# Second network of a two-network graph kernel: x turned by VectorE block transposes, variance from sums and squares

### What does this kernel compute?

```python
x = _layernorm(x + _L0_gnn_ref(x, adj, ...), axis=-1)      # first network, not touched
x = _layernorm(x + _L1_gnn_ref(x, adj, ...), axis=-1)      # second network

def layer(h, params):                                      # twice, h is (128 graphs, 64 nodes, 384)
    wl, b_l, ws, b_s, wr, b_r, g, beta = params
    u = jnp.einsum('bid,bjd->bij', h, h) / temper
    a = jax.nn.softmax(u, axis=-1)
    delta = a * adjacency_matrix
    attn = delta / (jnp.sum(delta, axis=-1, keepdims=True) + 1e-10)
    hl = h @ wl.T + b_l
    hs = h @ ws.T + b_s
    hr = h @ wr.T + b_r
    diag_a = jnp.diagonal(attn, axis1=1, axis2=2)
    ctx = (jnp.einsum('bij,bjd->bid', attn * upper, hl) + diag_a[..., None] * hs
           + jnp.einsum('bij,bjd->bid', attn * lower, hr))
    mean = ctx.mean(-1, keepdims=True)
    var = ctx.var(-1, keepdims=True)
    o = (ctx - mean) / jnp.sqrt(var + LN_EPS) * g + beta
    return (jax.nn.relu(o), None)
```

### What does the change do?

All of it lies in the second network. The transposes of layer 0's input leave TensorE (but for the very first group's): four DMAs load the group as 32x32 blocks, placed so that a block transpose on VectorE (`turn_x`) gives the rows turned to columns in SBUF; ScalarE and now GpSimd split it (`split_x`). The three jobs T of layer 0 leave the turn of banks. The batch-norm statistics of the context are replaced: VectorE's context instruction also accumulates its sum, ScalarE squares the deviations and accumulates them (`deviations`), and VectorE forms the variance (`variance`) and the centred value (`centre`) at the start of the following body. Some of the orders change: GpSimd takes `diagonal` at the end of a body instead of its start, and VectorE's residual stands behind `mask_exp`, its last tile behind the last biases.

```diff
-            order += [] if last and k == INST - 1 else head
+            order += head if nl else []
             order += rows[3][1:]
             order += [("C", l, g, t) for t in range(GT)]
         return order
 
-    HEAD = [("T", 0, 0, c) for c in range(KC)]
-    jobs = Plan(plan(False), plan(True), HEAD, skips=[("C", l, 0, 0) for l in range(LAYERS)])
+    jobs = Plan(plan(), plan(), [], skips=[("C", 0, 0, 0), ("C", 1, 1, 0)])
...
-        XT = sb("xt", [P, GT, D])
+        XB = sb("xb", [P, KC, GT * P])
+        XT = [sb(f"xt{g}", [P, KC, GT * P]) for g in range(PAIR)]
...
+        xbg = x.rearrange("(g r i) (c q j) -> g q i c r j", r=GT * P // BLOCK, i=BLOCK, q=P // BLOCK, j=BLOCK)
+        XB_DMAS = P // BLOCK
...
-            def load_xt(step, g):
-                sp.dma_start(XT[:, :, :], xg[step * PAIR + g]).then_inc(xt_in, 16)
+            def load_xb(step, g):
+
+                for q in range(XB_DMAS):
+                    rows = XB[q * BLOCK:(q + 1) * BLOCK, :, :].rearrange("i c (r j) -> i c r j", j=BLOCK)
+                    sp.dma_start(rows, xbg[step * PAIR + g][q]).then_inc(xb_in, 16)
...
-            load_xt(0, 1)
+            load_xb(0, 1)
...
-                sp.wait_ge(bank_full, jobs.done(("T", 0, 1, KC - 1), it))
-                load_xt(it + 1, 0)
+                sp.wait_ge(xt_made, (it * PAIR + 2) * KC)
+                load_xb(it + 1, 0)
                 for g in range(PAIR):
                     sp.wait_ge(a_free[g], it + 1)
                     load_a(it + 1, g)
+                sp.wait_ge(xt_made, (it * PAIR + 3) * KC)
+                load_xb(it + 1, 1)
                 sp.wait_ge(x_free[0], it + 1)
                 load_x(it + 1, 0)
-                sp.wait_ge(bank_full, jobs.done(("T", 0, 0, KC - 1), it))
-                load_xt(it + 1, 1)
...
+            def head(it, l, g):
+
+                pe.wait_ge(o_ready, it * PAIR + g + 1)
+                for c in range(KC):
+                    ps = start(("T", l, g, c), it)
+                    for t in range(GT):
+                        last = pe.transpose(ps[:, t * P:(t + 1) * P], O[g][:, t, c * P:(c + 1) * P], ident[:, :])
+                    last.then_inc(bank_full, 1)
+
+            def score_parts(it, l, g):
+
+                pe.wait_ge(em_done, it * INST + (l * PAIR + g + 1))
+                for c in range(KC):
+
+                    if l == 0:
+                        pe.wait_ge(xt_lo, (it * PAIR + g) * KC + c + 1)
...
+                    if following(k)[0]:
                         head(*ahead)
...
-            head(0, 0, 0, first=True)
+            pe.wait_ge(x_in[0], 16)
+            for c in range(KC):
+                for t in range(GT):
+                    last = pe.transpose(bank[c][:, t * P:(t + 1) * P], X[0][:, t, c * P:(c + 1) * P], ident[:, :])
+                last.then_inc(xt_made, 1)
...
+            def split_x(it, g, first=False):
+
+                if not first:
+                    act.wait_ge(bank_full, jobs.done(("R", LAYERS - 1, g, (GT - 1, SELF)), it - 1))
+                for c in range(KC):
+                    act.wait_ge(xt_made, (it * PAIR + g) * KC + c + 1)
+                    src = bank[c][:, :] if first and g == 0 else XT[g][:, c, :]
+                    act.activation(HT[g][:, 0, c, :], src, ACT.Copy).then_inc(ht_hi, 1)
+
...
+            def deviations(it, l, g):
+
+                act.wait_ge(nm_ready, it * INST + (l * PAIR + g + 1))
+                for t in range(GT):
+                    ins = act.activation(HS[:, t, :], O[g][:, t, :], ACT.Square, bias=NM[:, t:t + 1], scale=1.0,
+                                         accum_out=VS[:, t:t + 1])
+                ins.then_inc(dev_done, 1)
...
+                    if k == 0 and first:
+                        split_x(0, 1, first=True)
                     split_p(it, l, g)
                     split_r(it, l, g, 2)
                     split_r(it, l, g, 3, (UPPER,))
-                    if on:
+                    if following(k)[0]:
                         split_t(*ahead)
                     split_r(it, l, g, 3, (LOWER,))
                     if on:
                         copy_hlo(*ahead)
+                    if k >= PAIR and not last:
+                        split_x(it + 1, k - PAIR)
+                    if on:
                         exps(*ahead)
+                    deviations(it, l, g)
...
+            def split_x(it, g):
+                for c in range(KC):
+                    pool.wait_ge(ht_hi, (it * INST + g) * KC + (c + 1))
+                    pool.tensor_tensor(HT[g][:, 1, c, :], XT[g][:, c, :], as_f32(HT[g][:, 0, c, :]), ALU.subtract).then_inc(xt_lo, 1)
+
...
-                    diagonal(it, l, g)
                     split_r(it, l, g, 0)
                     split_r(it, l, g, 1)
+                    if k == 0 and first:
+                        split_x(0, 1)
                     split_p(it, l, g)
                     split_r(it, l, g, 2)
                     split_r(it, l, g, 3)
+                    if k >= PAIR and not last:
+                        split_x(it + 1, k - PAIR)
                     if k == 0 and not first:
                         final_deviation(it - 1, 1)
                     if k == INST - 1:
                         final_deviation(it, 0)
                     if on and following(k)[0] == 0:
                         masks(it + (k == INST - 1), following(k)[1])
+                    if on:
+                        diagonal(*ahead)
...
+            def turn_x(it, g, first=False):
+
+                m = it * PAIR + g
+                dve.wait_ge(xb_in, m * (XB_DMAS * 16))
+                if not first:
+                    dve.wait_ge(xt_lo, (m - 1) * KC)
+                for c in range(KC):
+                    dve.transpose(XT[g][:, c, :], XB[:, c, :]).then_inc(xt_made, 1)
+
...
-            def statistics(it, l, g):
+            def sums(it, l, g):
 
                 n = it * INST + (l * PAIR + g)
                 dve.wait_ge(dg_done, n + 2)
@@ -1280,23 +1327,27 @@
                     ps = full(("C", l, g, t), it)
                     step(dve.tensor_scalar(SS[:, t:t + 1], ps[:, D:D + 1], DG[:, t:t + 1], None, ALU.add))
                     dve.scalar_tensor_tensor(O[g][:, t, :], HS[:, t, :], DG[:, t:t + 1], ps[:, 0:D],
-                                             ALU.mult, ALU.add).then_inc(drained, 1)
-                for t in range(GT):
-                    dve.wait_ge(drained, jobs.drained(("C", l, g, t), it))
-                    s = step(dve.bn_stats(ST[:, t, :], O[g][:, t, :]))
-                own(it, s)
-                dve.tensor_scalar(scratch[:, 6:7], DG[:, 0:1], 0.0, None, ALU.mult)
-                for t in range(GT):
-                    s = step(dve.bn_aggr(MV[:, t, :], ST[:, t, :]))
+                                             ALU.mult, ALU.add, accum_out=SM[:, t:t + 1]).then_inc(drained, 1)
+                dve.wait_ge(drained, jobs.drained(("C", l, g, GT - 1), it))
+                dve.tensor_scalar(NM[:, :], SM[:, :], -1.0 / D, None, ALU.mult).then_inc(nm_ready, 1)
                 dve.wait_ge(z_done, n + 1)
                 dve.scalar_tensor_tensor(DEN[:, :], Z[g][:, :], 1e-10, SS[:, :], ALU.mult, ALU.add).then_inc(den_done, 1)
                 dve.wait_ge(den_done, n + 1)
-                own(it, step(dve.tensor_tensor(D2[:, :], DEN[:, :], DEN[:, :], ALU.mult)))
-                dve.scalar_tensor_tensor(VV[:, :], D2[:, :], 1e-12, MV[:, :, 1], ALU.mult, ALU.add).then_inc(var_ready, 1)
-                for t in range(GT):
-                    ins = dve.scalar_tensor_tensor(O[g][:, t, :], O[g][:, t, :], MV[:, t, 0:1], gain[:, l, :],
-                                                   ALU.subtract, ALU.mult)
-                step(ins)
+                step(dve.scalar_tensor_tensor(D2[:, :], DEN[:, :], 1e-12, DEN[:, :], ALU.mult, ALU.mult))
+
+            def variance(now, it, l, g):
+
+                dve.wait_ge(dev_done, it * INST + (l * PAIR + g + 1))
+                own(now, count[0])
+                dve.scalar_tensor_tensor(VV[:, :], VS[:, :], 1.0 / D, D2[:, :], ALU.mult, ALU.add).then_inc(var_ready, 1)
+
+            def centre(l, g, tiles):
+
+                for t in tiles:
+                    ins = dve.scalar_tensor_tensor(O[g][:, t, :], O[g][:, t, :], NM[:, t:t + 1], gain[:, l, :],
+                                                   ALU.add, ALU.mult)
+                if GT - 1 in tiles:
+                    step(ins)
 
...
+                    some = k or not first
                     add_bias(it, l, g, 0, (UPPER, LOWER))
-                    if k or not first:
+                    if some:
+                        variance(it, before, pl, pg)
+                        centre(pl, pg, range(0, 2))
+                    add_bias(it, l, g, 0, (SELF,))
+                    if some:
+                        centre(pl, pg, range(2, GT))
+                    else:
+                        turn_x(0, 1, first=True)
+                    add_bias(it, l, g, 1, (UPPER,))
```

(73 more changed lines are left out.)

### What does the profiler show before the change?

The page is one execution under the profiler, slowest core; times in us unless marked ns, Lnnn a source line. Parts: engine busy times, 40 slices in busy tenths (PEclk is TensorE's granted clock), DMA queues, the critical chain, the costliest instruction groups (busy, mean ns, idle before and its releaser), DMA issues.

```text
span 1760.8 us, 31386 instructions
## 1 busy us (share of the span) xinstructions
PE 1702.4 (97%) x9938; PEld 1615.9 (92%) x9938; DVE 1371.3 (78%) x3191; ACT 643.2 (37%) x1402; POOL 856.3 (49%) x916
## 2 busy tenths in 40 slices
PE   8999999999999999999499999999999999999994
PEld 7999999999999999998499999999999999999994
DVE  5676676767667676767578989889798897988977
ACT  4333333433333343333333332333323333333332
POOL 5344544534454453444245555555455554555543
PEclk9999999999999999999799999999999999999997
DMA  8011120211112021111300201112011120111101
GB/s 267 5 59 61 40 80 3 74 43 58 60 39 80 3 74 43 59 39 46 120 25 31 84 0 54 60 36 78 0 55 59 36 78 0 60 54 36 55 1 36
DMA packets 82106, 92.05 MB, mean 52 GB/s; under 512 B 28784, under 2 KB 75888, under 8 KB 82032
## 3 DMA queue, kind: packets, MB, share of 16 engines
q1 hardware_dynamic: 82032, 91.24, 16.4%
HBM read 66.06 MB, written 25.17 MB: 52 GB/s over the span
## 4 chain that ended last, share of the span: by engine, by line
PE 46%; DVE 3%; issue 1%; POOL 0%; ACT 0%; POOLq 0%; DVEq 0%; ACTq 0%
PE core_bank L996 32%; PE core_bank L1008 7%; PE core_u L968 3%; PE core_bank L958 2%; PE core_u L988 1%; PE core_u L977 1%; PE core_u L980 1%; DVE n_hb L1256 0%; DVE n_em L1265 0%; DVE core_o L1297 0%; DVE n_st L1286 0%; DVE core_o L1321 0%; DVE core_o L1308 0%; POOL n_hl L1146 0%; DVE core_o L1282 0%
## 5 line engine op out<-in xcount | busy, mean ns | idle before, releaser
L996 PE MATMUL core_bank<-core_w,n_ht 128*128 128x384 f32 x3456 | 621.7, 336 | 0.9 <-DVE n_hb L1256 0.9
L996 PEld LDWEIGHTS core_bank<-core_w,n_ht 128*128 128x128 f32 x3456 | 597.9, 188 | 1.5 <-DVE n_hb L1256 1.2
L333 PE MATMUL core_bank<-n_ht,core_w 128*128 128x512 f32 x1728 | 406.3, 391 | 2.0 <-DVE core_w L605 2.0
L333 PEld LDWEIGHTS core_bank<-n_ht,core_w 128*128 128x128 f32 x1728 | 324.7, 189 | 67.9 <-POOL n_ht L513 2.4
L1146 POOL TENSOR_TENSOR n_hl<-n_hb,n_hl 128x384 fp32r<-128x384 f32 x256 | 259.9, 1034 | 133.8 <-ACT n_hl L1074 132.2
L1074 ACT ACTIVATE n_hl<-n_hb 128x384 fp32r<-128x384 f32 x256 | 128.0, 523 | 413.9 <-DVE n_hb L1256 413.9
L551 POOL TENSOR_TENSOR n_hl<-n_hb,n_hl 128x384 fp32r<-128x384 f32 x128 | 119.6, 945 | 207.2 <-ACT n_hl L443 207.2
L646 DVE TENSOR_TENSOR n_n<-core_bank,n_n 128x512 fp32r<-128x512 f32 x192 | 131.7, 687 | 108.6 <-ACT n_n L427 107.2
L356 PE MATMUL core_bank<-core_w,n_ht 128*128 128x384 f32 x1152 | 215.4, 337 | 0.0
L356 PEld LDWEIGHTS core_bank<-core_w,n_ht 128*128 128x128 f32 x1152 | 200.1, 188 | 2.5
L427 ACT ACTIVATE n_n<-core_bank 128x512 fp32r<-128x512 f32 x192 | 114.3, 596 | 231.2 <-PE core_bank L333 231.2
(11 more groups left out here) (119 smaller groups left out, 2212.6 us busy)
## 6 DMA issues: line engine op xcount, KB each, us to landing
n_f<-in_x_t SPq DMA_DIRECT2D x48, 256.0 KB, 4.4
core_x<-in_x SPq DMA_DIRECT2D x16, 768.0 KB, 4.6
x<-core_o SPq DMA_DIRECT2D x16, 768.0 KB, 3.7
core_x<-x SPq DMA_DIRECT2D x16, 768.0 KB, 4.5
out<-core_o SPq DMA_DIRECT2D x16, 768.0 KB, 3.9
n_xt<-x SPq DMA_DIRECT2D x15, 768.0 KB, 5.0
core_a<-in_adj SPq DMA_DIRECT2D x32, 64.0 KB, 3.0
n_at<-in_adj_t SPq DMA_DIRECT2D x32, 64.0 KB, 2.9
```

The costliest lines, as they stand in the source:

```text
L333: last = pe.matmul(ps[:, :], lhsT=W[l][side][a][:, k, c * P:(c + 1) * P], rhs=HT[g][b][:, k, :], start=(k == 0 and j == 0), stop=(k == KC ...
L996: last = pe.matmul(ps[:, 0:D], lhsT=HT[g][:, a, c, t * P:(t + 1) * P], rhs=W[l][m][b][:, c, :], start=(c == 0 and j == 0), stop=(c == KC - ...
```

### How fast was the old version?

| | |
|---|---|
| time, median of 3 runs | 1763.38 us (1761.39 to 1763.51) |
| the profiled execution, its own time | 1762.58 us |
| its span in the profile | 1760.8 us |
| PE (TensorE) busy | 1702.4 us, 97% |
| VectorE (DVE) busy | 1371.3 us, 78% |
| ScalarE (ACT) busy | 643.2 us, 37% |
| GpSimd (POOL) busy | 856.3 us, 49% |
| DMA queue 1 | 82032 packets, 91.24 MB, 16.4% of 16 engines |
| second network, 900 to 1740 us: PE, DVE, ACT, POOL busy | 832.9, 739.2, 298.3, 447.4 of 840 us |
| VectorE statistics of the context there, BATCH_NORM_STATS2 of 128x384, each | 546 ns, four a body |
| TensorE transposes of x there (128x128 from n_xt) | 22.1 us busy, 168 of them |
| granted TensorE clock there | 1.00 |

### Faster or slower?

The kernel now needs 1.6% less time.

The kernel now takes 1733.89 us (median of 4 runs, 1731.87 to 1735.14) against 1762.39 us before (4 runs, 1760.47 to 1763.51). The ratio is 0.9837, with a 95% interval of 0.9825 to 0.9849: 28.5 us less.

What follows compares the result with a forecast made beforehand. It took TensorE, busy 833 of 840 us in the second network, to set the pace. 1763.4 us less 31 leaving its queue, plus 13 for a late mask and 5 at the start, gave about 1750 us, range 1733 to 1769.

Steps and rivals of the forecast that it cites:

- What leaves TensorE: TensorE's queue, second network: transposes of x and a bank wait, 3.7 us a step, plus 0.4 for the split; some 31 us.
- GpSimd's subtractions make the mask late: Body 0: three subtractions delay the power, VectorE's context and the mask's low part; 1.7 us a step, 13 us in all.
- The block load ahead of the constants: At the start: the load delays constants VectorE already waited for; 5 us charged once, beyond the slack of six banks.
- The bound on the load: One block load, 6144 pieces of 128 bytes, 384 an engine at 56 ns a packet: at most 21 us, perhaps half.
- the way to the slow side: Load of 21 us or more, XB late in body 2: start 12 us, each step 4 us, about 1776 us; slower: 0.17.
- VectorE's lighter statistics: VectorE loses statistics, four times 546 ns a body, gains block transposes of 0.6 us each; its total falls.

### Why was the prediction right or wrong?

The main cause of the 28.5 us is TensorE: it paces the second network, and the change takes fifteen sets of twelve transposes and the waits around them out of its queue. Put back as dead work, with nothing else changed, the transposes cost 17.6 of the 28.5 us. The rest, about 11 us, is waits. A step is four bodies (one layer's work on one group each), counted from 0 and measured between TensorE's transposes of the exponentials E; body 0 went from 28.56 to 25.84 us and body 3 from 27.21 to 25.58 us, 4.35 us a step, of which about 2.7 us are transposes and the other 1.7 us waits, for banks that VectorE drains and for operands that it splits. Put in one after another, the new orders gave 7.1 us (1762.2 to 1755.1), the block transposes 13.0 (to 1742.1) and the sums and squares 8.2 (to 1733.9).

The sum of the forecast had three terms: 31 us leave TensorE, 13 us come from a mask that GpSimd makes late, 5 us from the start. Measured between the first and the last body they are 30.6, 0 and 2.4 us. The term of 13 us is most of the 16 us by which the forecast of 1750 us missed the measured 1733.9.

**What leaves TensorE: right.** The forecast had 3.7 us a step of transposes and one bank wait and 0.4 us for the split, 31 us in all. The trace shows 4.35 us in a step of the middle. The fourteen later bodies in which TensorE had turned x are 29.3 us shorter together, and the first body lost a set of 1.3 us as well: 30.6 us. But the forecast tied the waits to the transposes, and they would have gone without that: with x still turned on TensorE and only the orders changed (scaling and residual later on VectorE, the diagonal product later on GpSimd) the kernel took 1755.1 us against 1762.2, and its body 0 of step 1, which VectorE enters without a jump back in its loop, had no wait left (26.92 us).

**GpSimd's subtractions make the mask late, 13 us: wrong, the step that failed.** The forecast charged 1.7 us a step, since three subtractions new on GpSimd delay the last layer norm's power, then VectorE's context, then the mask. Its first half came true: in body 3 VectorE waited 2.21 us for that power, and the context started 2.6 us later in the body than before (1.7 us after TensorE began body 0, where it had been 0.9 us ahead of it). The step from there, that the mask ends late and its low part comes 1 to 2 us after TensorE wants it, did not happen. The mask started 15.0 us into body 0 instead of 16.2, and its low part was done 0.6 us before it was wanted. Between lay what the forecast did not subtract from the same chain. VectorE's residual, 2.2 us ahead of the mask before, now stands behind it, and the statistics take 0.6 us there instead of 2.8. The residual is what counts: with three tiles of it put back ahead of the mask, and nothing else changed, the kernel took 1743.6 us, 9.7 us more, and TensorE waited 1.47 us for just this low part in body 0. With the old statistics and centring back instead, body 0 of step 1, which VectorE enters without a jump back in its loop, took 25.93 us against 25.85 in the changed kernel, so there they cost next to nothing. The chain across the two engines should have been written out to the mask's start with all that the diff moves.

**The block load ahead of the constants, 5 us: the sign right, the size too large.** The first biases started 3.0 us later, and TensorE waited 1.2 us for a bank and 0.7 us more for the mask's low part in the same body. That body is 1.1 us longer than before although a set of transposes of 1.3 us has left it: 2.4 us. The bound on the load took the mean time of a packet of 1.1 KB, 56 ns, for one of 128 bytes. In the middle of the second network a packet takes 21 ns in the mean of all (19.8% of 16 engines over 420 us, by 62464 packets), and by the packet records 13 ns for the 49152 of 128 bytes; each quarter of a load lands in 3.8 us. So the way to the slow side, a load of 21 us that arrives late for its block transposes in every step, did not come about: VectorE never waited for a block load in the loop. (Its 1776 us also leaves out the 13 us of the mask.)

**VectorE's lighter statistics: right in direction, for a reason that the forecast had not.** It counted them as VectorE time, which falls. With the batch-norm statistics and the centring put back where they were the kernel took 1742.1 us, so sums and squares are worth 8.2 us on top of the block transposes. But with sums and squares kept, and twelve one-element instructions added to VectorE's loop, it took 1744.1 us: the gain was gone. Both kernels are slower in the five bodies right behind a turn of VectorE's loop (the jump back to its start), by 1.5 and 1.8 us each, and within 0.1 us of the changed one in body 0 of step 1, which has no turn ahead of it (25.93 and 25.84 against 25.85 us). What counts is that VectorE's loop, 353 instructions long by the program, loads no instructions while it runs. Neither part alone gets there (361 instructions with sums and squares only, 391 with block transposes only), and in the kernel before it is longer than either (399). That the change gained this was luck, as far as the forecast goes: it had no term for it.

Without the block transposes the same sums and squares, beside the new orders, gave 1754.2 us against 1755.1, no measurable difference. VectorE's idle time at the turn was 2.9 us instead of 1.5 there, while with no turn ahead both kernels' body 0 took 26.92 us.

The kernel before, whose loop is long as well, idles only 0.4 us at the turn. The packets of the instruction queue explain it: in each of the six kernels that load instructions VectorE's first bias behind the turn starts 2.0 to 2.2 us after such a packet. Before the change a centring of 3.26 us stands last, and the packet starts 1.6 us before it ends; where short instructions of 0.16 us stand last it starts 0.9 us after them, and VectorE is idle 3.0 us. Moving the centring alone from one place to the other took the idle time from 0.9 to 3.0 us. What stays open is whether the loop's length decides or where its ends fall among the blocks that are loaded: no loop between 353 and 361 instructions, and none of 353 at another place, was run.

### What carries over to other kernels?

Where one engine paces a stage, count what leaves its queue and then look, body by body, at the distance between two fixed points of that queue: bodies without a wait agreed within 0.05 us here, so its own work and its waits come apart. Look at them all, not at one from the middle: the one that was not entered through a turn of the loop told here which waits belonged to the turn. Before charging a wait for a later producer, add up the consumer's chain after all reorderings, since moving the residual of three tiles, which nobody was waiting for, behind the mask, which TensorE needed, was worth 9.7 us here. And look for the instruction queues in the DMA view: twelve instructions more in a loop cost 10.3 us, though their own time was under 1 us a step in a body with slack.

### What did the runs show of the hardware?

- VectorE's loop of 353 instructions loaded none between 1160 and 1580 us; with 361, 365, 391 and 399 instructions queue 14 moved 19 or 20 packets of 8 KB in that window. VectorE's first instruction behind the turn started 2.0 to 2.2 us after one of these packets, at all five turns of each kernel, and VectorE was idle 0.4 to 3.3 us there, least where long instructions stood last ahead of the turn. The Trainium skill, "Runtime: NRT & Kernel Launch", section "Instruction fetch mechanics", says that a taken branch whose target lies outside the two pages held forces a load before execution goes on. The idle times and the packets agree with it. The same section of the Trainium skill puts the capacity at 512 instructions for most engines; here the loads came back at 361.
- Transfers in runs of 128 bytes were cheap enough: 192 KB landed in 3.8 us, and a packet of 128 bytes took 13 ns of an engine's time, one of 1536 bytes 75 ns. 768 KB in rows of 1536 bytes landed in 4.5 us.
- A VectorE block transpose of 128x512 in fp32 takes 0.67 us, about as much as its subtractions of that size (0.69 us), so twelve TensorE transposes (1.31 us of the pacing engine) became 1.9 us of VectorE.
- VectorE's instructions with two operands in SBUF stretch beside GpSimd: in the changed kernel two centring instructions take 1.14 us in one place and 2.65 us in another, where GpSimd runs its own wide subtractions from 1163.69 to 1165.99 us:

```profile
1162.24 1.14 DVE L1347 SCALAR_TENSOR_TENSOR core_o<-core_o,n_nm,n_gain 128x384 f32<-128x384 f32 x2
...
1163.69 2.30 POOL L1181 TENSOR_TENSOR n_hl<-n_hb,n_hl 128x384 fp32r<-128x384 f32 x2
1163.76 2.65 DVE L1347 SCALAR_TENSOR_TENSOR core_o<-core_o,n_nm,n_gain 128x384 f32<-128x384 f32 x2
```

The Trainium skill, "GPSIMD Engine Reference", section "Specifications", names this contention for VectorE instructions with two SBUF inputs; this trace agrees, with a factor of 2.3.
